# Adding up four states' products on GpSimd in the last chunk of a selective scan, with all products on VectorE

### What does this kernel compute?

```python
proj = u @ W_x.T
d_in, Bm, Cm = jnp.split(proj, [D_INNER, D_INNER + D_STATE], axis=-1)
delta = jax.nn.softplus(d_in @ W_dt.T + b_dt)
A = -jnp.exp(A_log)
dA = jnp.exp(delta[..., None] * A)
dBu = delta[..., None] * Bm[:, :, None, :] * u[..., None]
def step(state, inp):
    dA_t, dBu_t, c_t = inp
    state = state * dA_t + dBu_t
    y_t = jnp.einsum('bdn,bn->bd', state, c_t)
    return (state, y_t)
...
y = jnp.transpose(ys, (1, 0, 2)) + u * D
y = y * silu(z)
out = y @ W_out.T + residual          # then a LayerNorm
...
h = silu(x @ w1.T * w1_s) * (x @ w2.T * w2_s)     # the FFN behind it
h = gelu(h @ h1.T * h1_s)
h = gelu(h @ h2.T * h2_s)
out = h @ w3.T * w3_s
```

### What does the change do?

All 48 products are VectorE's. In the last chunk GpSimd adds the products of four consecutive states together (three additions per group), and TensorE transposes only the fourth, the total; in the other chunks it transposes every product as before. In the last chunk the row of C comes to SBUF by DMA from DRAM, where it was written beside B, instead of by a matmul. In the first chunk both channel groups lie side by side, a decay of zero stands between them, and one scan instruction of 512 elements goes over both; the decays alternate between two PSUM tiles by tick. The places of the steps before and behind the scan are new.

```diff
-POOL_EVERY = 4
+GROUP = [1] * (NC - 1) + [4]
+C_FROM = NS * (NC - 1)
+C_SPREADS, C_BEHIND = 3, 5
...
 BEHIND = [   # places of the four parts of 256 tokens
...
-    ("S", ("gate", "all"), (80.857, 137.5, 125.5, None)), ("E", ("gated", 0), (82.625, 136.75, 124.5, 175)),
+    ("S", ("gate", "all"), (86.667, 135.5, 160, None)), ("E", ("gated", 0), (85.333, 149.143, 154, 186)),
...
-    ("V", ("gated", 3), (83.8, 140.8, 128.833, 160)), ("E", ("hidden1", 0), (85.667, 142.8, 130.714, 184)),
+    ("V", ("gated", 3), (88.8, 138.8, 153, 164)), ("E", ("hidden1", 0), (88.75, 149.5, 162, 194)),
...
-    ("S", ("hidden1", 3), (90.333, 155, 142.333, 187)), ("S", ("hidden1", "all"), (90.667, 157, 142.667, None)),
-    ("E", ("hidden2", 0), (94.333, 158, 150.5, 193)), ("S", ("hidden2", 0), (92.8, 160, 154, 189)),
+    ("S", ("hidden1", 3), (98.5, 163, 172, 201)), ("S", ("hidden1", "all"), (104.5, 164, 173, None)),
+    ("E", ("hidden2", 0), (113.333, 164, 170, 204)), ("S", ("hidden2", 0), (108.5, 166, 174, 204)),
...
-    ("S", ("hidden2", "all"), (101.75, 167, 170, None)), ("E", "down", (102.333, 168, 172, 203)),
-    ("V", "down", (104.5, 154, 155, 173)), ("E", ("centre", 2), (115.667, 171, 181, 205)),
+    ("S", ("hidden2", "all"), (128.333, 179, 184, None)), ("E", "down", (137.143, 178, 181, 212)),
+    ("V", "down", (132.5, 158, 159, 176)), ("E", ("centre", 2), (168, 192, 193, 214)),
...
+def leads(k):
+    c, n = divmod(k, NS)
+    return n % GROUP[c] == 0
+def adds(k):
+    return sum(not leads(j) for j in range(k + 1))
+def summed(k):
+    c, n = divmod(k, NS)
+    return n % GROUP[c] == GROUP[c] - 1
 def sums(k):
-    return k + 1
+    return sum(summed(j) for j in range(k + 1))
...
             @block.sync          # rows_out(c) now writes B and C to DRAM
+                def spread_c(k):
+                    c, n, t0, T = tick_of(k)
+                    if k - C_SPREADS >= C_FROM:
+                        sp.wait_ge(s["prod"], k - C_SPREADS + 1)
+                    sp.dma_start(c_sb[:, k % C_SPREADS, :],
+                                 scratch[NS + n:NS + n + 1, t0:t0 + T].to_broadcast([P, T])).then_inc(
+                        s[f"c_spread{k % C_SPREADS}"], 16)
...
             @block.tensor
-                    if third == 2 and 0 <= g < NS * NC:
+                    if third == 2 and 0 <= g < C_FROM:
...
-                        if g >= 1 and on_pool(g - 1):
-                            pe.wait_ge(s["c_copied"], pool_prods(g - 1))
-                        elif g >= 1:
-                            multiplied(pe, g - 1)
+                        if g >= 1:
+                            pe.wait_ge(s["prod"], g)
...
                     k = g - 3
-                    if third == 0 and 0 <= k < NS * NC:
-                        if k % NS == 0:
-                            start_sums(k // NS)
-                        multiplied(pe, k)
+                    if third == 0 and 0 <= k < NS * NC and not leads(k) and summed(k):
+                        c, n = divmod(k, NS)
+                        if n == GROUP[c] - 1:
+                            start_sums(c)
+                        pe.wait_ge(s["added"], adds(k))
+                        transposes(k)
+                    k = g - 2
+                    if third == 0 and 0 <= k < NS * NC and leads(k) and summed(k):
+                        c, n = divmod(k, NS)
+                        if n == 0:
+                            start_sums(c)
+                        pe.wait_ge(s["prod"], k + 1)
                         transposes(k)
...
             @block.scalar
-                        if k >= 1:
-                            act.wait_ge(s["state"], ND * (k - 1) + d + 1)
-                        nc.scalar.activation(da[d][:, 0:T], delta[:, d, t0:t0 + T], ACT.Exp,
+                        if c == 0:
+                            if d == 0 and k >= 2:
+                                act.wait_ge(s["state"], ND * (k - 1))
+                            decay = da[k % 2][:, d * T + d:(d + 1) * T]
+                        else:
+                            act.wait_ge(s["state"], ND * k if k == NS else ND * (k - 1) + d + 1)
+                            decay = da[d][:, 0:T]
+                        nc.scalar.activation(decay, delta[:, d, t0 + T - decay.shape[1]:t0 + T], ACT.Exp,
                                              scale=neg_a[:, d * NS + n:d * NS + n + 1]).then_inc(s["da"], 1)
-
-                    if third == 2 and 0 <= g < NS * NC and on_pool(g):
-                        T = CHUNKS[g // NS][1]
-                        act.wait_ge(s["c_full"], g + 1)
-                        if pool_prods(g) > 2:
-                            act.wait_ge(s["prod_g"], pool_prods(g) - 2)
-                        nc.scalar.activation(c_tile(g)[:, 0:T], c_all[:, 0:T], ACT.Copy).then_inc(s["c_copied"], 1)
...
             @block.gpsimd
-                    if third == 2 and 0 <= g - 1 < NS * NC and on_pool(g - 1):
-                        pool.wait_ge(s["c_copied"], pool_prods(g - 1))
-                        nc.gpsimd.tensor_tensor(*multiply(pool, g - 1, c_tile(g - 1))).then_inc(s["prod_g"], 1)
+                    k = g - 2
+                    if third == 2 and 0 <= k < NS * NC and not leads(k):
+                        T = CHUNKS[k // NS][1]
+                        pool.wait_ge(s["prod"], k + 1)
+                        if not leads(k - 1):
+                            pool.wait_ge(s["added"], adds(k - 1))
+                        total = prod[:, k % PRODS, :, 0:T]
+                        nc.gpsimd.tensor_tensor(total, total, prod[:, (k - 1) % PRODS, :, 0:T], ALU.add).then_inc(
+                            s["added"], 1)
...
             @block.vector
-                    if third < ND and 0 <= g < NS * NC:
+                    if (third < ND if g >= NS else third == 0) and 0 <= g < NS * NC:
...
-                        dve.wait_ge(s["da"], ND * g + d + 1)
-                        tile = state[:, g % RING, d, 0:T]
-                        nc.vector.tensor_tensor_scan(tile, da[d][:, 0:T], tile, carry[:, n, d:d + 1] if c else 0.0,
-                                                     ALU.mult, ALU.add).then_inc(s["state"], 1)
-                    if third == 2 and 0 <= g - 1 < NS * NC and not on_pool(g - 1):
-                        dve.wait_ge(s["c_full"], g)
-                        nc.vector.tensor_tensor(*multiply(dve, g - 1, c_all)).then_inc(s["prod"], 1)
+                        dve.wait_ge(s["da"], ND * (g + 1) if c == 0 else ND * g + d + 1)
+                        if c == 0:
+                            if g == 0:
+                                dve.wait_ge(s["breaks"], ND)
+                            tile = state_of(g).rearrange("p d t -> p (d t)")
+                            nc.vector.tensor_tensor_scan(tile, da[g % 2][:, 0:ND * T], tile, 0.0, ALU.mult,
+                                                         ALU.add).then_inc(s["state"], ND)
+                        else:
+                            tile = state_of(g)[:, d]
+                            nc.vector.tensor_tensor_scan(tile, da[d][:, 0:T], tile, carry[:, n, d:d + 1], ALU.mult,
+                                                         ALU.add).then_inc(s["state"], 1)
+                    if third == 2 and 0 <= g - 1 < NS * NC:
+                        k = g - 1
...
+                        if k < C_FROM:
+                            dve.wait_ge(s["c_full"], g)
+                            c_row = c_all[:, None, 0:T]
+                        else:
+                            dve.wait_ge(s[f"c_spread{k % C_SPREADS}"], 16 * ((k - C_FROM) // C_SPREADS + 1))
+                            c_row = c_sb[:, k % C_SPREADS, None, :]
+                        if k >= PRODS and summed(k - PRODS):
+                            dve.wait_ge(s["y_sum"], sums(k - PRODS))
+                        elif k >= PRODS:
+                            dve.wait_ge(s["added"], adds(k - PRODS + 1))
+                        nc.vector.tensor_tensor(prod[:, k % PRODS, :, 0:T], state_of(k), c_row.to_broadcast([P, ND, T]),
+                                                ALU.mult).then_inc(s["prod"], 1)
```

More of the change, by code:

```diff
@@ L96 @@
 BEFORE = [
[29 rows of a table removed]
[28 rows of a table added]
 ]
 BEHIND = [
[14 rows of a table removed]
-    ("S", ("gate", "all"), (80.857, 137.5, 125.5, None)), ("E", ("gated", 0), (82.625, 136.75, 124.5, 175)),
[33 rows of a table removed]
-    ("S", ("exp_h", 3), (214, 216, 221, 233)), ("S", ("exp_h", "all"), (215, 228, 224, None)),
[5 rows of a table removed]
[14 rows of a table added]
+    ("S", ("gate", "all"), (86.667, 135.5, 160, None)), ("E", ("gated", 0), (85.333, 149.143, 154, 186)),
[33 rows of a table added]
+    ("S", ("exp_h", 3), (224, 237, 232, 248)), ("S", ("exp_h", "all"), (227, 238, 242, None)),
[5 rows of a table added]
 ]
@@ L225, in softs @@
     return ND + c if c else i + 1
-def on_pool(k):
-    return k % POOL_EVERY == POOL_EVERY - 1
-def pool_prods(k):
-    return (k + 1) // POOL_EVERY
+def leads(k):
```

(70 more changed lines are left out.)

### What did one profiled run look like?

One profiled execution on the slowest core, in us unless ns is written; L12 is line 12 of the kernel. 1 busy time (PEld: TensorE's weight loads), 2 busy tenths in 40 slices (PEclk: granted clock), 3 DMA queues, 4 the chain that ended last, 5 costly groups with the idle time before them and its releaser, 6 DMA issues.

```text
span 268.9 us, 3985 instructions; the slowest of 8 cores (266.2 to 268.9 us)
## 1 busy us (share of the span) xinstructions
PE 227.5 (85%) x1154; PEld 175.8 (65%) x1154; DVE 181.8 (68%) x371; ACT 180.3 (67%) x402; POOL 136.2 (51%) x156
## 2 busy tenths in 40 slices
PE   6966799984359796899898789999999999877995
PEld 5836445453138573678787658888888888754664
DVE  0365559579989999989678998630012775778583
ACT  3264447999699888987897799963358744465440
POOL 2003567599999979999486896010111321521100
PEclk9796769999558979999999999999999999998699
DMA  7993237727634431141802100000000000000001
GB/s 149 321 327 117 80 68 51 39 25 131 126 86 78 109 44 39 41 56 33 69 30 51 38 3 1 2 0 0 2 0 1 2 0 1 0 2 0 0 21 61
DMA packets 7895, 14.84 MB, mean 55 GB/s; under 512 B 913, under 2 KB 5041, under 8 KB 7746
## 3 DMA queue, kind: packets, MB, share of 16 engines
q1 hardware_dynamic: 7872, 14.58, 27.1%
q10 hardware_dynamic: 2, 0.00, 0.0%
HBM read 13.99 MB, written 0.59 MB: 54 GB/s over the span
## 4 chain that ended last, share of the span: by engine, by line
PE 40%; DVE 20%; ACT 15%; issue 11%; DMA 8%; POOL 3%; SPq 1%; DVEq 1%; ACTq 0%; POOLq 0%
DVE state L1138 12%; DMA W<-in_w 8%; PE bank L633 8%; PE da L633 7%; ACT da L834 4%; PE bank L628 4%; PE bank L697 3%; DVE prod L1142 3%; PE c_all L633 3%; ACT L808 3%; PE bank L641 3%; ACT xn L847 2%; PE y L601 2%; PE da L628 2%; DVE xc L1146 1%
## 5 line engine op out<-in xcount | busy, mean ns | idle before, releaser
L1043 POOL TENSOR_TENSOR state<-du,b_sb 128x512 f32<-128x512 f32 (+1 forms) x48 | 78.3, 1638 | 17.8 <-ACT b_sb L924 14.1
L1138 DVE TENSOR_TENSOR_SCAN state<-da,carry,state 128x512 f32<-128x512 f32 (+1 forms) x64 | 62.2, 1003 | 5.7 <-ACT da L834 5.1
L834 ACT ACTIVATE da<-delta,neg_a 128x256 f32<-128x256 f32 (+1 forms) x96 | 51.2, 547 | 14.7 <-DVE state L1138 13.8
L601 PE MATMUL y<-HEAD,prod 128*128 128x128 f32 x256 | 37.5, 282 | 0.7 <-POOL prod L1025 0.6
L601 PEld LDWEIGHTS y<-HEAD,prod 128*128 128x128 f32 x256 | 31.5, 146 | 5.7 <-issue 2.2
L1142 DVE TENSOR_TENSOR prod<-state,c_all 128x512 f32<-128x512 f32 (+1 forms) x36 | 30.4, 845 | 4.2 <-PE c_all L618 4.2
L808 ACT ACT_TABLE_LOAD x25 | 32.1, 1283 | 1.7 <-PEq L1411 1.2
L1071 POOL TENSOR_SCALAR var<-var 128x2 f32<-128x2 f32 x20 | 5.0, 251 | 51.5 <-ACT xn L847 51.3
L1025 POOL TENSOR_TENSOR prod<-state,c_sb 128x512 f32<-128x512 f32 (+1 forms) x12 | 19.6, 1632 | 19.6 <-ACT c_sb L842 19.6
L618 PE MATMUL c_all<-bc,sel_c 96*128 96x256 bf16 (+1 forms) x48 | 15.6, 325 | 11.6 <-DVE prod L1142 11.2
L633 PE MATMUL bank<-h,W 128*128 128x256 f32 x104 | 24.4, 382 | 0.9 <-DVE h L1250 0.6
(11 more groups left out here) (211 smaller groups left out, 426.4 us busy)
## 6 DMA issues: line engine op xcount, KB each, us to landing
b_sb<-b_rows SPq DMA_DIRECT2D x16, 256.0 KB, 4.5
W<-in_w SPq DMA_DIRECT2D x1, 3716.0 KB, 21.7
b_sb<-b_rows SPq DMA_DIRECT2D x28, 128.0 KB, 4.4
h<-in_wmod SPq DMA_DIRECT2D x1, 640.0 KB, 11.3
W<-in_w SPq DMA_DIRECT2D x1, 544.0 KB, 8.0
out<-HEAD SPq DMA_DIRECT2D x4, 128.0 KB, 1.8
W<-in_w SPq DMA_DIRECT2D x1, 384.0 KB, 6.1
HEAD<-in_x SPq DMA_DIRECT2D x1, 384.0 KB, 9.2
```

Of the source, the lines that this page charges most:

```text
L601: last = nc.tensor.matmul(y_of(c, j, d), prod[:, k % PRODS, d, j * P:(j + 1) * P], ident, start=False, is_transpose=True, stop=(n == NS - ...
L834: nc.scalar.activation(da[d][:, 0:T], delta[:, d, t0:t0 + T], ACT.Exp, scale=neg_a[:, d * NS + n:d * NS + n + 1]).then_inc(s["da"], 1)
L1043: nc.gpsimd.tensor_tensor(state[:, k % RING, :, 0:T], du[:, :, t0:t0 + T], b_sb[:, k % SPREADS, None, 0:T].to_broadcast([P, ND, T]), ALU.m ...
L1138: nc.vector.tensor_tensor_scan(tile, da[d][:, 0:T], tile, carry[:, n, d:d + 1] if c else 0.0, ALU.mult, ALU.add).then_inc(s["state"], 1)
```

### How long did it take before?

| | |
|---|---|
| median of 3 runs | 271.73 us (271.21 to 272.55) |
| the profiled execution's own time | 270.83 us |
| its span on the slowest core | 268.9 us |
| spans of the eight cores | 266.2 to 268.9 us |
| busy: TensorE / VectorE / ScalarE / GpSimd | 227.5 / 181.8 / 180.3 / 136.2 us |

### Faster or slower?

The kernel now needs 3.8% more time.

| | before | after |
|---|---|---|
| median | 271.6 us | 281.99 us (281.2 to 282.69) |
| ratio | | 1.0385, 95% interval 1.0353 to 1.0416 |
| span of the slowest core | 268.9 us | 280.5 us |
| VectorE's first scan | 22.3 us | 24.2 us |
| first scan of the middle chunk | 70.7 us | 66.2 us |

The change made the kernel 3.9% slower, where 0.6% faster was forecast. The landmarks cut each span into stretches: up to the middle chunk 4.5 us were won, the middle chunk took 60.8 us instead of 61.7, the last chunk 55.9 instead of 48.4, and what stands behind the last transposes 97.6 instead of 88.1. In sum -4.5 - 0.9 + 7.5 + 9.5 = +11.6 us of span.

What follows compares the result with a forecast made beforehand. The prediction took VectorE to bound the middle chunk and TensorE alone the part from 181 us on; its terms 1.2 + 2 - 7 + 2.1 = -1.7 gave about 270.0 us, range 264 to 277.

Steps and rivals of the forecast that it cites:

- The last chunk shrinks by 7 us, because TensorE loses 48 transposes and the C matmuls: Last chunk: TensorE adds up 4 instead of 16 products, so the stretch goes from 48 to about 41 us: -7.
- VectorE goes to about 40 us: Last chunk: VectorE's busy time goes from 37.24 to about 40 us, GpSimd's from 28.10 to about 38.3.
- The middle chunk costs 4.8 us and gives 2.8 back: Middle chunk: four products of 1.2 us come to VectorE; ScalarE's C copies and waits for GpSimd's products go: +2 us.
- About 23 matmuls go behind the last tick, 4.6 us, of which half vanish in TensorE's idle time: +2.1: Behind the last tick: new orders add about 23 hidden-layer matmuls of 0.2 us; idle 7.7 us may take half: +2.1.
- The first chunk loses 1.4 us to the fused scan and gains four products: +1.2: First chunk: one scan of about 1.27 us replaces two of 0.68; four products of 0.66 come to VectorE: +1.2 us.
- The way to the other side: GpSimd's chain keeps the last chunk at 47 us, 4.8 and 4.6 us count fully: 277 us; slower by over 0.5%: 0.34.

### Why was the prediction wrong?

**The main cause.** Two parts of the change each cost more than they save, measured alone on the kernel before: moving GpSimd's 12 products to VectorE took the kernel from 271.1 to 278.6 us (+7.4), and the new last chunk (copied C, groups of four, its products on VectorE) from 271.1 to 279.1 us (+8.0). The last chunk's four products are in both, so the two do not add up cleanly. The changed kernel with the old orders of work took 288.7 us, 17.7 over the kernel before; the new orders then won 6.7 us back, which leaves 282.0. Stretch by stretch the change was forecast to bring +1.2 us up to the middle chunk, +2 in it, -7 in the last chunk and +2.1 behind it; measured were -4.5, -0.9, +7.5 and +9.5.

**"The last chunk shrinks by 7 us, because TensorE loses 48 transposes and the C matmuls": this step failed, with the wrong sign.** The forecast read TensorE's 43.94 busy us of 48 as the bound. The work did go, TensorE's busy time in the last chunk fell from 44.3 to 38.2 us, and the chunk grew from 48.4 to 55.9 us. In the chain of waits of the kernel before, from 135 to 185 us, the transposes (`PE y`) are only 3.1%, and VectorE's scans (`DVE state`, 13.7%) and ScalarE's decays (`ACT da`, 5.3%) stand in it beside TensorE's work for the layers behind:

```profile
by line: issue 15.6%; PE bank L633 14.5%; DVE state L1138 13.7%; DVE prod L1142 5.4%; ACT da L834 5.3%; PE bank L628 4.3%; PE da L633 4.3%; PE bank L641 4.3%; ACT g L976 4.3%; ACT xn L847 4.0%; PE y L601 3.1%; ACT g L984 2.7%; POOL prod L10
```

Two kernels that differ only in the groups say the same: with C copied and every product transposed 280.9 us, with the 48 transposes replaced by GpSimd's additions 279.1, and the two intervals of the ratio overlap. With groups and C still by matmul the kernel took 277.6 us.

**The landing time of the copies was not in the sum at all.** In the changed kernel VectorE stood idle for 8.4 us before four products of the last chunk until their copies had landed. The median copy landed 6.9 us after its issue, and single ones took up to 12.0. Three slots, each freed by the product three states back, then leave no less than 6.9/3 = 2.3 us for a state (an estimate) in a loop whose VectorE work is 2 x 0.73 + 0.66 = 2.1 us. With six slots and nothing else changed the kernel took 277.1 instead of 282.0 us, and the last chunk 50.7 instead of 55.9. The same queue also carries the copies of B, whose landing went from 3.9 to 7.9 us; GpSimd waited 5.5 us for them.

**"VectorE goes to about 40 us" in the last chunk was close (41.1), and hid an error.** The product was priced at 0.66 us, its duration with C in PSUM. With C in SBUF it took 0.87 us on average and up to 1.78, while GpSimd was at work: 3.4 us more over 16 products. In the run with six slots, where no copy held VectorE up, the average was 1.08 us.

**"The middle chunk costs 4.8 us and gives 2.8 back": about right for the products alone, and what they cost elsewhere was missing.** With the products moved and the orders left alone, the middle chunk grew by 2.9 us, so 1.9 of the 4.8 came back. But in the same kernel the last chunk grew by 5.0 us, where the forecast had only 2.6 us more of VectorE's time and no cost for it. In the middle chunk ScalarE's waits for scans went from 6.0 to 10.8 us and TensorE's, for the product that frees the one tile of C, from 5.0 to 10.7, which shows how a later product reaches the other engines. The -0.9 of the changed kernel is the work of its orders: with the old ones the same kernel needs 71.9 us there, 10.2 more than before. With the new orders ScalarE's table loads in this stretch are 5 instead of 11; how much that brings was not tried.

**"About 23 matmuls go behind the last tick, 4.6 us, of which half vanish in TensorE's idle time: +2.1": right in kind, mis-sized more than fourfold.** (Half of 4.6 is 2.3 and not 2.1; this changes nothing.) The stretch grew by 9.5 us. It got 44 matmuls more (445 against 401), which made TensorE busy 6.7 us longer, and its idle time grew from 7.6 to 10.4 us instead of absorbing any. With the old orders the same changed kernel had 401 matmuls and 86.5 us there, so the whole growth is the orders'.

**"The first chunk loses 1.4 us to the fused scan and gains four products: +1.2": a miss in the good direction.** The middle chunk began 4.5 us earlier with the new orders, and only 0.3 us earlier with the old ones (70.4 against 70.7), so this too is the orders' gain. The fused scan took 1.21 us against two of 0.68: 19.4 against 20.4 us for the chunk.

**The way to the other side was named, and ended too low.** It had GpSimd's additions keep the last chunk at 47 us, with VectorE's 4.8 us in the middle chunk and the 4.6 us behind the last tick counted in full, and said 277 us. Put into the forecast's own sum (-1 for -7 in the last chunk, 4.8 for 2, 4.6 for 2.1) these terms give 270.0 + 6 + 2.8 + 2.5 = 281.3 us, not 277. That this is near the measured 282.0 is luck: the last chunk took 55.9 us and not 47, the stretch behind grew by 9.5 and not 4.6, and the new orders won 4.5 us ahead of the middle chunk. The copies were in neither way.

What stays open: with the old orders the changed kernel is 10.2 us slower in the middle chunk and 9.6 in the last. The last is about what the new last chunk costs alone (+9.0). In the middle the moved products account for 2.9, and 7.3 us are unexplained. The copies are not their cause: with the old orders and C by matmul the middle chunk took 72.2 us. The fused first scan and the transposes that stand one tick earlier were not tried alone. In the run with the old orders VectorE stood 3.75 us before one product of the middle chunk, right behind the first chunk's gating of the sum, which fits the earlier transposes, but that is argued and not shown. Nor was the move of the last chunk's four products tried alone, so what they, the groups and the copies cost each is not separated. Why groups and copies cost less together than apart is a reading from the waits only.

### What carries over to other kernels?

A busy share of 90% does not say that an engine sets the pace: here 6.1 us were taken off it and the stretch grew by 7.5. Ask which wait ends last in that stretch, and try the part alone. A ring of slots filled by DMA should hold at least the landing time under load, divided by the time of a step, in slots: here three were too few for landings of 7 to 12 us and steps of a little over 2, and six took 4.9 us off; where another limit stood in front, with the old orders, six took nothing off. When an order of work is refitted to a change, judge both together: the new orders won 6.7 us and were still only a repair of 17.7. And before stretches of two kernels are compared, their landmarks must be the same event: the last product that VectorE makes in the middle chunk is that of the 15th state before and of the 16th after, so the first scan of the last chunk serves here.

### What did the runs show of the hardware?

A VectorE product with both operands in SBUF and one with an operand in PSUM take the same time alone (0.66 us for 512 columns), but only the first is held up by GpSimd. In one kernel the 12 products with C from PSUM took 673 ns on average and the 16 with C from SBUF 1081 ns. In the kernel with C in PSUM in the last chunk too, its 16 products took 659 to 689 ns beside the same GpSimd additions. A product with C from SBUF that began during a GpSimd multiplication took 1.35 us and ended 0.56 us after it, so it did not share the time but waited. The loss is mutual: GpSimd's additions took up to 1.65 us beside products read from SBUF, and at most 1.27 us in the kernel where C stayed in PSUM:

```profile
L1080 POOL TENSOR_TENSOR prod<-prod x12: 1253/1264/1647, 141.5 to 188.3; 128x512 f32<-128x512 f32 x12
```

```profile
L1081 POOL TENSOR_TENSOR prod<-prod x12: 1261/1267/1274, 142.7 to 186.9; 128x512 f32<-128x512 f32 x12
```

The first fence is the kernel with C copied to SBUF, the second the one with C in PSUM; both have the same additions. The Trainium skill, page "SBUF — State Buffer", section "SBUF: two separate sides", states that VectorE and GpSimd share a pair of ports under an exclusive lock, and that a VectorE instruction with two SBUF inputs takes it against a GpSimd instruction that reads SBUF, the loser blocking for the whole of the other. The traces here agree, with the 1.35 us of a product that began second and the 0.68 of one that began first.

A copy of one 1 KB row to 128 partitions landed after 3.9 us (median) in the last chunk while only those of B ran. In the changed kernel, with C's added, those of C took 6.9 and those of B 7.9 us, and with three more slots 8.7 and 8.6. A second stream alone does not fix the figure: with the new last chunk on the kernel before, C's took 4.0 and B's 5.6 us.

TensorE's granted clock in the last chunk was 1.00 before, with TensorE busy 44.3 of 48.4 us, and 0.82 after, with 38.2 of 55.9; that is a mix of its two levels, 1.2 and 2.4 GHz. With six slots and the same 38.2 us of work in 50.7 it was 0.87. Behind the last transposes it was 1.00 again. Its price was not measured by itself. In the chain of waits of the changed kernel's last chunk the TensorE lines listed are 3.6%, so little of that stretch waited for TensorE.
